# Last tile of every w3 load moved as a transfer of its own over 96 partitions, left-over rows of the sparse experts stacked without a gap

## What was changed

The last unit of every w3 load (tiles 9 and 10) becomes two transfers: tile 9 over 128 partitions and tile 10 over partitions 0 to 95. The 32 rows that are left out are padding; what the first, whole load put there stays, and meets zeros of the hidden values. Both transfers add to the same semaphore, so its readers wait for twice the count. The second half's 44 left-over rows now start at row 44 instead of 64, both in the weights as laid out in HBM and in the hidden values, so that rows 0 to 87 are used. The shared expert's w3 is loaded whole, its last unit in two transfers.

```diff
+TAIL_ROWS = 96
-assert S_TAIL <= FEW and HALVES * S_OWN + 1 == FT
+assert HALVES * S_TAIL <= 96 and HALVES * S_OWN + 1 == FT
...
+    def down_landed(e, u):
+
+        return 16 * (e + 1) * (2 if u == W3_UNITS - 1 else 1)
+
...
             def load_down(w, u):
                 t0, n = DOWN[u]
+                if u == W3_UNITS - 1:
+                    sp.dma_start(w3_raw[:, t0:FT - 1], w[:, t0:FT - 1]).then_inc(ld_down[u], 16)
+                    sp.dma_start(w3_raw[0:TAIL_ROWS, FT - 1], w[0:TAIL_ROWS, FT - 1]).then_inc(ld_down[u], 16)
+                    return
                 sp.dma_start(w3_raw[:, t0:t0 + n], w[:, t0:t0 + n]).then_inc(ld_down[u], 16)
...
-            for u in range(W3_UNITS):
+            for u in range(W3_UNITS - 1):
                 load_down(w3[0], u)
+            sp.dma_start(w3_raw[:, FT - 2:FT - 1], w3[0, :, FT - 2:FT - 1]).then_inc(ld_down[W3_UNITS - 1], 16)
+            sp.dma_start(w3_raw[:, FT - 1], w3[0, :, FT - 1]).then_inc(ld_down[W3_UNITS - 1], 16)
...
             def hi_w3(e, u):
-                act.wait_ge(ld_down[u], 16 * (e + 1))
+                act.wait_ge(ld_down[u], down_landed(e, u))
...
                 for g in range(HALVES):
                     own = own_rows(g)
-                    last = v.tensor_tensor(hS[own, S_OWN, FEW * g:FEW * g + S_TAIL], act_a[own, S_OWN * P:CW],
+                    last = v.tensor_tensor(hS[own, S_OWN, S_TAIL * g:S_TAIL * g + S_TAIL], act_a[own, S_OWN * P:CW],
                                            few_row(NC)[own, S_OWN * P:CW], ALU.mult)
...
             def down_few(e, u):
-                pe.wait_ge(ld_down[u], 16 * (e + 1))
+                pe.wait_ge(ld_down[u], down_landed(e, u))
...
     for g in range(HALVES):
-        few[:, FEW * g:FEW * g + S_TAIL, HALVES * S_OWN] = halves[:, g, S_OWN * P:]
+        few[:, S_TAIL * g:S_TAIL * g + S_TAIL, HALVES * S_OWN] = halves[:, g, S_OWN * P:]
```

## The computation

```python
x: (128, 512)        w1, w2: (16, 512, 1365)      w3: (16, 1365, 512)
sw1, sw2: (512, 1365)   sw3: (1365, 512)          # all float32

def _swiglu(x, w1, w2, w3):
    a = x @ w1
    return a * jax.nn.sigmoid(a) * (x @ w2) @ w3

gate_out = x @ gate_w + routing_bias
top_v, top_i = jax.lax.top_k(gate_out, 4)
chosen = jax.nn.one_hot(top_i, 16).sum(axis=-2)
probs = jax.nn.softmax(jnp.where(chosen > 0, gate_out, NEG), axis=-1)
weights = probs * chosen
out = _swiglu(x, sw1, sw2, sw3)
for e in range(16):
    out = out + _swiglu(x, w1[e], w2[e], w3[e]) * weights[..., e:e + 1]
```

## Where the time went without the edit

| | |
|---|---|
| measured runs | 479.59, 478.92, 477.60 us, median 478.92 |
| span of the profiled execution | 477.2 us (no other time is listed for it) |
| PE (TensorE matmul) busy | 465.5 us, 98% |
| DVE (VectorE) busy | 259.5 us, 54% |
| ACT (ScalarE) busy | 189.7 us, 40% |
| DMA | 24946 packets, 191.77 MB, mean 402 GB/s |
| granted TensorE clock | 0.993 of full |
| w3 loads, 3 tiles | 768 KB, 24 for full and 24 for sparse experts, median 6.1 and 10.6 us from issue to landing |
| w3 loads, 2 tiles | 512 KB, 8 and 8, median 6.6 and 9.9 us |

### One profiled run, no edit

The page is one execution under the profiler, slowest core; times in us unless marked ns, Lnnn a source line. Parts: engine busy times, 40 slices in busy tenths (PEclk is TensorE's granted clock), DMA queues, the critical chain, the costliest instruction groups (busy, mean ns, idle before and its releaser), DMA issues.

```text
span 477.2 us, 6581 instructions
## 1 busy us (share of the span) xinstructions
PE 465.5 (98%) x2632; PEld 298.6 (63%) x2632; DVE 259.5 (54%) x339; ACT 189.7 (40%) x215; POOL 7.5 (2%) x37
## 2 busy tenths in 40 slices
PE   7989899999999999999999999999999999999997
PEld 4747433456676586666767666666666666667653
DVE  6644440026688375744675385465649366456513
ACT  1020110115667265446463642655545364463210
POOL 2000000001000000000000000000000000000000
PEclk9999899999999999999999999999999999999999
DMA  8999999999959998999999999999999999999994
GB/s 330 426 430 422 430 426 429 423 414 417 420 207 411 406 428 312 411 418 408 431 413 429 396 412 422 408 425 419 424 410 423 423 400 429 423 400 429 400 418 174
DMA packets 24946, 191.77 MB, mean 402 GB/s; under 512 B 2746, under 2 KB 3130, under 8 KB 12500
## 3 DMA queue, kind: packets, MB, share of 16 engines
q1 hardware_dynamic: 24720, 191.21, 96.9%
q10 hardware_dynamic: 196, 0.14, 0.1%
HBM read 191.08 MB, written 0.26 MB: 401 GB/s over the span
## 4 chain that ended last, share of the span: by engine, by line
PE 94%; DVE 3%; DMA 1%; issue 1%; ACT 0%; POOL 0%; DVEq 0%; POOLq 0%
PE ps L1810 17%; PE ps L1832 16%; PE ps L1898 13%; PE ps L1913 9%; PE ps L1817 8%; PE ps L1461 4%; PE ps L1625 3%; PE ps L1880 2%; PE ps L1656 2%; PE ps L1642 2%; PE ps L1454 1%; PE ps L1523 1%; PE ps L1920 1%; PE ps L1884 1%; PE ps L1513 1%; PE ps L1846 1%
## 5 line engine op out<-in xcount | busy, mean ns | idle before, releaser
L1045 DVE TENSOR_TENSOR s_lo<-w_all,s_hi 128x1365 fp32r<-128x1365 f32 x52 | 80.4, 1577 | 27.5 <-ACT s_hi L781 27.3
L781 ACT CAST s_hi<-w_all 128x1365 fp32r<-128x1365 f32 x52 | 68.3, 1336 | 21.4 <-PE ps L1898 7.7
L1810 PE MATMUL ps<-s_hi,xT_hi 128*128 128x512 f32 (+1 forms) x192 | 75.3, 392 | 0.1
L1810 PE MATMUL ps<-s_lo,xT_hi 128*128 128x512 f32 (+1 forms) x192 | 70.5, 369 | 0.0
L1832 PE MATMUL ps<-w_all,exS 128*64 128x172 f32 (+1 forms) x416 | 64.3, 455 | 0.0
L794 ACT CAST s_hi<-w_raw 128x1536 fp32r<-128x1536 f32 (+1 forms) x32 | 43.7, 1372 | 30.5 <-PE ps L1817 25.6
L1059 DVE TENSOR_TENSOR s_lo<-w_raw,s_hi 128x1536 fp32r<-128x1536 f32 (+1 forms) x32 | 51.0, 1615 | 0.0
L1817 PE MATMUL ps<-s_hi,xT_lo 128*128 128x512 f32 (+1 forms) x192 | 50.5, 371 | 0.0
L1832 PEld LDWEIGHTS ps<-w_all,exS 128*64 128x64 f32 x416 | 28.1, 137 | 35.2 <-issue 35.0
L1913 PE MATMUL ps<-w_raw,hTS 128*64 128x512 f32 (+1 forms) x176 | 44.8, 602 | 0.0
L1810 PEld LDWEIGHTS ps<-s_hi,xT_hi 128*128 128x128 f32 x192 | 36.1, 188 | 11.6 <-issue 3.4
(11 more groups left out here) (347 smaller groups left out, 547.7 us busy)
## 6 DMA issues: line engine op xcount, KB each, us to landing
w_all<-in_w SPq DMA_DIRECT2D x49, 1368.0 KB, 12.1
w_set<-in_w SPq DMA_DIRECT2D x15, 2048.0 KB, 25.0
w_raw<-in_w SPq DMA_DIRECT2D x24, 768.0 KB, 6.1
w_raw<-in_w3s SPq DMA_DIRECT2D x24, 768.0 KB, 10.6
raw_more<-in_w SPq DMA_DIRECT2D x13, 1368.0 KB, 10.1
w_all<-in_sw SPq DMA_DIRECT2D x4, 1368.0 KB, 20.4
w_raw<-in_w SPq DMA_DIRECT2D x8, 512.0 KB, 6.6
w_raw<-in_w3s SPq DMA_DIRECT2D x8, 512.0 KB, 9.9
```

Source lines behind the costliest of these rows:

```text
L781: a.copy(s_hi[pair_of(g)][:, 0:F1], raw[:, 0:F1]).then_inc(hi_ready, 1)
L1045: v.tensor_tensor(s_lo[pair][:, 0:F1], raw[:, 0:F1], s_hi[pair][:, 0:F1].bitcast(F32), ALU.subtract).then_inc(lo_ready, 1)
L1810: mm(bank(i + c0 // D)[:, 0:n], xT_hi[:, k], w[:, c0:c0 + n], start=(k == 0 and w is s_hi[pair_of(g)]), stop=False)
```

## A guess before measuring

TensorE was taken to bound the expert loop by a hair, transfers close behind; 0 us in the loop and at most small, cancelling terms at the end summed to 0 us, so 478.8 us, range 477.0 to 480.6.

## On the chip

The kernel now needs 2.0% more time.

The changed kernel takes 488.13 us (median, 486.88 to 489.06) against 479.25 us for the kernel before, run on the same chip. The ratio is 1.0201, with a 95% interval of 1.0179 to 1.0223: 2% slower, 8.9 us. In the profiles the span grows from 477.2 to 485.2 us. Bytes fall as planned, from 191.77 to 190.80 MB, and the rate of the transfers falls further.

The account below looks back on a forecast made before the run.

Parts of the forecast that it names:

- TensorE sets the time by a hair, the transfers are close behind, so saved bytes are worth nothing: Expert loop: TensorE's chain runs without a gap, DMA engines 99 to 103% busy; 0.98 MB less gains 0 us.
- Smaller packets cost 0.04 us each on their engine, so packets and bytes cancel: w3 loads: 6 more packets on each engine cost 0.24 us, against 0.16 us saved by bytes; hidden in the loop.
- the sum: Loop and end of kernel together: 0 us change, between -0.4 and +0.5.
- 0.24 - 0.16 = 0.08 us: Each w3 load: 0.24 us for added packets against 0.16 us saved by bytes, both behind TensorE in the loop.
- one load's worth at the end: Last w3 loads: a queue 64 KB shorter gives back at most 0.2 us, more packets cost about as much.
- The strongest way to the other side is a queue that falls behind, with the backlog in the last loads, 482 us: w3 loads: packets and second transfer cost 0.3 us an expert, 4.5 us over 15, partly hidden; slower by over 0.5%: 0.11.
- The chance of one in nine for a loss: Whole kernel: slower by over 0.5%, given a chance of 0.11.

## Review

### Why the prediction was wrong

**The main cause.** The change made the kernel 2.0% slower (488.13 against 479.25 us) because the new transfer of the last w3 tile covers 96 of the 128 SBUF partitions. Around such a transfer the 16 DMA engines, as busy as ever, move 329 to 333 GB/s for about 4 us instead of 427 to 438 (314 to 318 us), and transfers that were only just fast enough fall behind. With that one number put back from 96 to 128, everything else of the change kept, the kernel took 478.34 us, level with the kernel before (ratio 1.0004, interval 0.9986 to 1.0022).

**"TensorE sets the time by a hair, the transfers are close behind, so saved bytes are worth nothing": right.** TensorE waited for no transfer in the loop before, with DMA at 417 GB/s and its engines busy all the time. A kernel with the saved bytes but without the short range took 478.62 us (ratio 1.0009), so 0.98 MB fewer bytes gain nothing here. The same balance means that a few per cent off the transfer rate can't be hidden for long.

**"Smaller packets cost 0.04 us each on their engine, so packets and bytes cancel": the step that failed.** Both its size and its kind were wrong. With 128 partitions a packet of 2,048 bytes takes 84 ns and one of 4,096 bytes 159 ns (medians), so the price of cutting one in two is 9 ns, not 40. The 0.04 us had been read from two stretches of 10 us, 403 GB/s in one "with many w3 packets" and 428 in one with few. By the trace's records they hold 258 and 254 w3 packets, and all 128 of the smaller ones are in the faster stretch; the slower one holds the moment (304 us) when the queue had nearly run out of work and the next w3 load was issued, with packets of up to 1,046 ns. So that difference isn't a price of packets, and a kernel with 27,251 packets in place of 24,946 and the same bytes ran in the same time. What the sum left out was the range of partitions. In the changed kernel the 2,048-byte packets rose to 106 ns on average, and the 10,944-byte packets of the untouched w1 and w2 loads from 416 to 433 ns.

**How large that term is.** The median landing time of the three-tile w3 loads of full experts rose from 6.9 to 12.7 us between the stretches 200 to 260 and 380 to 440 us, while it stayed at 6.2 and 6.1 us before. The pairs of experts come 40.77 us apart, so 180 us are some 9 experts, and each adds 5.8 / 9 = 0.65 us net of the bytes saved. The prediction had 0.24 - 0.16 = 0.08 us for it, took it for hidden behind TensorE in the loop, and put only one load's worth at the end. That is a second fault in the sum: the landing times show that a queue with so little slack carries each load's excess on to the next. Even 0.08 us over 15 loads would come to as much as 1.2 us of backlog, where the sum ended at 0.5.

**"The strongest way to the other side is a queue that falls behind, with the backlog in the last loads, 482 us": right path, wrong trigger, too small.** It named small packets and 0.3 us an expert, where it was the partition range and about twice that. The path was as described: the first load of the last expert's w3 was issued 2.2 us late (454.61 instead of 452.42 us), and these loads took 23.0 us to land instead of 17.0. That makes 8.2 us, and the profiled span grew by 8.0. The chance of one in nine for a loss was too small for a sum that rested on an unmeasured price, in a kernel whose transfers had no room.

**That it is the short range, and any short range.** Cutting the kernel before to 96 partitions for its last two tiles, without any added transfer or packet, took it to 505.29 us (ratio 1.0547); twice as many bytes go over the short range there as in the change, and the loss is three times as large. (This kernel and the one with 64 partitions leave part of the weights unloaded; they serve for timing alone.) Cutting the tile to 64 partitions took 486.49 us and to 112 partitions 490.96 us. The stacking of the left-over rows alone took 477.53 us (ratio 0.9987).

**The mechanism underneath is partly open.** The traces show packets up to twice as long while a short-range transfer is in work (176 against 84 ns), and packets of 545 ns on average, against 411, in the whole transfer right behind it. That looks like engines which write through the same entry into SBUF at the same time, and which stay out of step for a few us; no run here shows which engine wrote where, so this is argued, not shown. Every short range here also skips the same rows in HBM, so the runs don't tell the two ends of the transfer apart. Nor do they show why 112 partitions cost more than 64.

The Trainium skill, page "SBUF — State Buffer", section "Door 1: The DMA port swizzle", says that partitions reach SBUF through 16 ports, that 0 to 63 all lie on eight of them, and 64 to 127 on the other eight. The longer packets of the 64-partition range (a mean of 106 ns for 2,048 bytes) agree with that. But by the table of that section partitions 64 to 95 already take in all of the other eight ports, so the ranges of 96 and 112 reach all 16, and their packets are as long (106 and 107 ns). Ports left out can't be the whole reason. The same page has a rule, under "The DMA setup-cost knee", that asks for 128 partitions in transfers that set the time. The traces agree on the partitions: three kernels with all 128 partitions in every w3 load took 477.5 to 478.6 us, four with a short range 486.5 to 505.3 us. The other half of the rule, the largest single transfers, made no difference here: with 16 more transfers for the same bytes, all over 128 partitions, the kernel took 478.34 us.

### What to carry to other kernels

Padding rows in a load over all 128 partitions can be cheaper than leaving them out: here 64 KB less a load cost 0.65 us of queue time each, because a transfer over 64, 96 or 112 partitions slows itself and the one behind it. Where bytes are to be saved in a kernel whose transfers run without a gap, take them off the row length and keep the 128 partitions, and first ask whether anybody waits for the bytes. Don't take the price of a packet from two stretches with different work; take it from the time of packets of two sizes.

### What the runs showed of the hardware that was not expected

- A range short of 128 partitions costs other transfers too: 10,944-byte packets at a mean of 433 to 457 ns instead of 416, though their own shape was unchanged.
- Packets down to 1.5 KB had nearly no price of their own: 66 ns for 1,536 bytes (mean), 84 for 2,048, 159 for 4,096, 234 for 6,144 and 411 for 10,944 (medians), that is about 37 ns for each 1,000 bytes and 9 ns besides.
- The DMA share of the loop said nearly the same in the kernels compared over it (1.01 to 1.02), at 376 as at 417 GB/s. Busy engines are no sign of a full rate; the GB/s beside the share is what tells.
